# A two-layer block on eight cores: the gates of both halves brought together, the idle constants moved and split over column groups, a new order of loads

## The chip, the cores and the metric

One Trainium2 chip, all 8 cores, each with one of 8 sequences; no core talks to another. The cores lie on two dies, 0 to 3 and 4 to 7. The metric is the device time of the slowest core, in microseconds. The kernel is written instruction by instruction, with a queue and semaphores for each engine: TensorE (PE), VectorE (DVE), ScalarE (ACT), GpSimd (POOL) and SyncE (SP), which issues the loads.

## What is computed

x has 8 x 256 x 256 values (sequence, token, channel), all float32. Each of four steps is a residual with a layer norm:

```
x = LN(x + L0_attn(x))   r, i = sigmoid(x Wa'), sigmoid(x Wx'); a = exp(-8 softplus(-Lam) r)
                         h_t = a_t h_(t-1) + sqrt(1 - a_t^2) (i_t x_t)      (a scan over tokens)
x = LN(x + L0_ffn(x))    h = x down; the best 2 of 8 experts per token by x router;
                         every expert: gelu(gelu(h or 0) w1 + b1) w2 + b2, hidden sizes 128 to 512;
                         + 0.1 shared expert; up; + gelu(x) core
x = LN(x + L1_attn(x))   q, k = elu + 1, v; decayed running sums of k v and k; out = (q kv / (q k)) w_out
x = LN(x + L1_ffn(x))    silu(x W1') * (x W3'), a Hadamard transform over 1024, W2'
```

An expert that a token does not choose gets h = 0 and still adds a constant, gelu(b1) w2 + b2. These constants do not depend on x: one row of 128 values for each expert. They are called the idle constants here.

## The kernel before

A sequence is worked in two halves of 128 tokens (HALVES, index h); channels are on the partitions, in 2 groups of 128 (CT, index c). A scan of half 1 continues half 0's. All orders are written out by hand: at the end of each engine's block stands a list of calls, and the engine runs them one after the other.

The start. SP issues vectors, Wa's first half, x of half 0, Wa's second half, Wx, x of half 1, consts, then (behind a wait for part_zero) b2_rows, the second expert weights (ew2a, ew2b), dense (down, router, shared), the first expert weights ew1a, rows_sb (a broadcast of three bias vectors over the partitions), w2, ew1b, core, attn, w1, w3. gate_products(h, g) computes r (g = 0) and i (g = 1); ACT's gate() takes the tanh of them, tanhs() an exp and a tanh of the decay, root() a square root. DVE follows with square, gate_w, gated_x, step_input, scans and states, turn_y turns x + state to tokens, ln1 and ln1_end make the first norm, to_channels turns it back, copy brings it to SBUF as x1_turned. down(0) (L344) and logits(0) start the feed-forward; h_act takes the gelu of h. ACT can hold only some functions at a time; a change of set is an ACT_TABLE_LOAD, and load_table() forces one early by a dummy activation. ACT's order before is exp (start), gelu (for b1_spread), exp, sqrt, tanh, sqrt, gelu.

The feed-forward of layer 0. 20 tiles of 128 hidden units of the experts, ordered by ORDER = [3, 7, 2, 6, 1, 5, 0, 4], and one of the shared expert: first(h, t) (L381), hidden(h, t) on ACT (gelu), second(h, t) (L406) adds the tiles of an expert in one of two banks, combine(h, o) on DVE multiplies by the gate and frees the bank. DVE's routing(h, 0 to 5) finds the gates; router_bias (L1116) prepares the router's bias from rows_sb. turn_mix and up close it, core adds gelu(x) core, and a second norm follows (ln2_sum, ln2, ln2_end).

The idle constants: b1_spread is a zeroed tile of 21 x 128 columns with gelu(b1) of tile t in the last column of block t. For expert e the product with b1_spread shifted by e columns adds w2' gelu(b1) into row e of idle_bank. idle(lo, hi) (L323) does these 20 products; idle_copy brings the rows to SBUF as idle_rows. The part of a token's gates that is left (rest_tok, one less its gates), turned, multiplies idle_rows in second(h, 20).

Layer 1 follows: qkv, scans, denominators, turn_inverses, attention_out, ln3, then ff_first and ff_second with a Hadamard transform of W2 (butterflies on DVE, split_high and had_copy on ACT, hadamard on PE) spread between the other steps, and ln4.

A product of float32 is two records of MATMUL in the trace, "x2", each with a weight load (PEld).

Of the kernel before, what the change touches and what calls it, by code (L numbers as in the profile page):

```python
# [30 lines left out]
MORE = 27  # L31
OUTS = E + 1
# [6 lines left out]
COST = [1e-7 * 2 * L * h for h in HID]  # L39

# [9 lines left out]

WA = _cols(CT * D)
WX = _cols(CT * D)
DOWN = _cols(CT * L)
# [31 lines left out]
HEADS = D // HEAD  # L85
C_ID, C_HAD, C_ROWS = 0, P, 2 * P
C_HEAD = 3 * P
C_REV = C_HEAD + P + HEADS // 2
C_COST = C_REV + E
CCOLS = C_COST + E  # L90


def program(nc, x_in, weights, vectors, rows, b2_rows, consts, out):
    f32 = mybir.dt.float32
    ALU, ACT, AX = mybir.AluOpType, mybir.ActivationFunctionType, mybir.AxisListType
    seq = x_in.shape[1]
    assert seq == HALVES * P

    with ExitStack() as ctx:
# [13 lines left out]
        cst, vec = sb("consts_sb", [P, CCOLS]), sb("vectors_sb", [P, VCOLS])  # L113
        row = sb("rows_sb", [P, 2 * D + E])

        x = sb("x_turned", [P, CT, seq])
# [10 lines left out]
        b1_spread = sb("gelu_of_b1_spread", [P, NB1 + 1, P])  # L127
# [52 lines left out]
        def S2(name):  # L180
# [4 lines left out]
        vec_loaded, cst_loaded, rows_loaded = (S(n, 16) for n in ("vec_loaded", "cst_loaded", "rows_loaded"))  # L185
        x_loaded, wa_loaded = ([S(f"{n}_{i}_loaded", 16) for i in range(2)] for n in ("x", "wa"))
        wx_loaded, dense_loaded, w2_loaded, ew2a_loaded, ew2b_loaded, ew1a_loaded, ew1b_loaded, core_loaded, attn_loaded, w1_loaded, w3_loaded = (
            S(n, 16) for n in ("wx_loaded", "dense_loaded", "w2_loaded", "ew2a_loaded", "ew2b_loaded", "ew1a_loaded", "ew1b_loaded", "core_loaded", "attn_loaded", "w1_loaded", "w3_loaded"))
# [31 lines left out]
        def gate_out(h, g, c):  # L220

            n = g * CT + c
            return upto[:, n * P:(n + 1) * P] if h else bank[n][:, 0:P]
# [11 lines left out]
        def _(sp):  # L235
            def load(lo, hi, signal):
                sp.dma_start(w[:, lo:hi], weights[:, lo:hi]).then_inc(signal.sem, 16)  # L237

            def load_x(h):
                sp.dma_start(x[:, :, at(h)], x_in[:, at(h)].rearrange("(c p) t -> p c t", p=P)).then_inc(x_loaded[h].sem, 16)  # L240
# [28 lines left out]
        def _(pe):  # L269
            def gate_products(h, g):  # L270
                if g == 0:
                    pe.wait_ge(x_loaded[h].sem, 16)
                base, loaded, signal = ((WA, wa_loaded, r_z), (WX, [wx_loaded], i_z))[g]
                for c in range(CT):
                    if h == 0 and c < len(loaded):
                        pe.wait_ge(loaded[c].sem, 16)
                    for kt in range(CT):
                        col = base + (c * CT + kt) * P
                        last = pe.matmul(gate_out(h, g, c), w[:, col:col + P], x[:, kt, at(h)],  # L279
                                         start=kt == 0, stop=kt == CT - 1)  # L280
                    last.then_inc(signal[h].sem, 1)

            def keep_warm(n):

                for _ in range(n):
                    pe.matmul(bank[7][:], warm[:].broadcast_to([P, P]), warm[:].broadcast_to([P, 512]), start=True, stop=True)
# [23 lines left out]
            def idle(lo, hi):  # L310

                if lo == 0:
                    pe.wait_ge(cst_loaded.sem, 16)
# [14 lines left out]
            def turn_y(h):  # L328
                pe.wait_ge(y_ready[h].sem, y_ready[h].nth())
# [192 lines left out]

            for i in range(3):
                first(0, i)
            second(0, 0)
            second(0, 1)
            for i in range(3, 6):
                first(0, i)
            second(0, 2)
            second(0, 3)  # L530
            first(0, 6)
            first(0, 7)
            turn_y(1)
            second(0, 4)
            second(0, 5)
            core(0)
            for i in range(8, 11):
                first(0, i)
            second(0, 6)
            second(0, 7)  # L540
            for i in range(11, 14):
                first(0, i)
            for i in range(8, 12):
                second(0, i)
            turn_gates(0)
# [773 lines left out]
```

## Time and profile before

| | us |
|---|---|
| time, median of 3 runs (lowest to highest) | 91.04 (91.01 to 91.47) |
| the profiled execution | 90.8 |
| its span, slowest core (quickest core) | 89.0 (86.0) |
| PE busy in it | 76.8 (86%) |
| PE weight loads | 69.6 (78%) |
| DVE busy | 58.9 (66%) |
| ACT busy | 45.2 (51%) |
| POOL busy | 12.4 (14%) |
| loaded from HBM | 8.83 MB |

The span runs from a core's first to its last instruction; the execution's own time is that of the whole chip and includes what lies around it. All times in rows are counted from the start of a core's span. "Idle before, releaser" is what ended an engine's idle time. The profile's page is of the slowest core, core 7; where another core is meant, the row's group says so.

### The profile page before, as it was taken

What the parts mean: (1) busy time and instruction counts of PE and PEld (TensorE: products, weight loads), DVE (VectorE), ACT (ScalarE), POOL (GpSimd) and SP (SyncE); (2) the same over time, 40 slices, a digit from 0 to 9 for tenths busy, and PEclk for the clock granted to TensorE, in tenths of its full rate; (3) what the DMA queues carried; (4) which work ended last, traced back from release to release, by engine and by line L of the source; (5) the groups of instructions that cost most, each with busy time, mean ns of one, the idle gap of its engine ahead of it and who ended that gap; (6) DMA issues with size and microseconds to landing.
All of it is one profiled execution on the core that took longest, in us unless ns stands there. A gap on an engine that the chain in (4) does not pass through costs nothing.

```text
span 89.0 us, 1580 instructions; the slowest of 8 cores (86.0 to 89.0 us)
## 1 busy us (share of the span) xinstructions
PE 76.8 (86%) x544; PEld 69.6 (78%) x544; DVE 58.9 (66%) x202; ACT 45.2 (51%) x122; POOL 12.4 (14%) x25
## 2 busy tenths in 40 slices
PE   5387999916979799998998989999999999999920
PEld 2086999906969699997898769899998879999900
DVE  0662573905989989695999778179797832529650
ACT  6692999282736376799970610464313242212720
POOL 7700001303000390002000212020003010001100
PEclk9999999999999999999999999999999999999997
DMA  0889999999999991000000000000000000000101
GB/s 7 152 180 231 288 312 263 117 304 327 337 315 331 361 401 55 0 7 0 0 0 0 0 0 0 7 4 0 0 0 0 0 0 7 0 0 0 59 0 59
DMA packets 3161, 9.18 MB, mean 103 GB/s; under 512 B 457, under 2 KB 1490, under 8 KB 2642
## 3 DMA queue, kind: packets, MB, share of 16 engines
q1 hardware_dynamic: 3154, 9.09, 34.6%
q8 instruction: 4, 0.07, 0.3%
q14 instruction: 3, 0.02, 0.1%
HBM read 8.83 MB, written 0.26 MB: 102 GB/s over the span
## 4 chain that ended last, share of the span: by engine, by line
PE 54%; DVE 16%; DMA 15%; SPq 6%; issue 4%; POOL 1%; ACT 1%; DVEq 0%; POOLq 0%
PE bank L493 16%; DMA rows_sb<-in_rows 15%; PE bank L505 8%; PE bank L406 7%; PE bank L381 6%; SPq L237 4%; PE bank L447 3%; DVE w_sums L1079 3%; PE bank L480 2%; PE bank L424 2%; PE bank L337 2%; PE bank L295 2%; PE bank L344 1%; PE bank L467 1%; PE bank L353 1%
## 5 line engine op out<-in xcount | busy, mean ns | idle before, releaser
L493 PE MATMUL bank<-x_turned,weights_sb 128*128 128x128 f32 x128 | 16.0, 276 | 0.0
L493 PEld LDWEIGHTS bank<-x_turned,weights_sb 128*128 128x128 f32 x128 | 15.5, 192 | 0.4 <-ACT x_turned L653 0.2
L713 ACT ACTIVATE expert_hidden<-bank,vectors_sb 128x128 f32<-128x128 f32 x42 | 12.7, 374 | 4.4 <-PE bank L381 4.1
L406 PE MATMUL bank<-weights_sb,expert_hidden 128*128 128x128 f32 x80 | 12.2, 280 | 0.5 <-ACT expert_hidden L713 0.4
L381 PE MATMUL bank<-gelu_h,weights_sb 128*128 128x128 f32 x84 | 11.8, 277 | 0.0
L406 PEld LDWEIGHTS bank<-weights_sb,expert_hidden 128*128 128x128 f32 x80 | 10.5, 191 | 1.3 <-ACT expert_hidden L713 0.7
L381 PEld LDWEIGHTS bank<-gelu_h,weights_sb 128*128 128x128 f32 x84 | 10.8, 192 | 0.3 <-ACT gelu_h L704 0.2
L279 PEld LDWEIGHTS bank<-x_turned,weights_sb 128*128 128x128 f32 x32 | 7.0, 330 | 4.3 <-DMA x_turned<-in_x_t 3.5
L741 ACT ACTIVATE expert_hidden<-bank 128x128 f32<-128x128 f32 x16 | 4.3, 275 | 10.9 <-PE bank L493 10.8
L279 PE MATMUL bank<-x_turned,weights_sb 128*128 128x128 f32 x32 | 7.5, 430 | 2.4 <-DMA x_turned<-in_x_t 1.9
L1226 POOL TENSOR_TENSOR ln_rstd<-ln_rstd,neg_half 128x1 f32<-128x1 f32 x7 | 4.0, 567 | 38.4 <-DVE ln_rstd L893 38.4
L1020 DVE SCALAR_TENSOR_TENSOR expert_hidden<-expert_hidden,bank 128x128 f32<-128x128 f32 x16 | 4.5, 280 | 7.3 <-ACT expert_hidden L741 7.3
L505 PE MATMUL bank<-weights_sb,expert_hidden 128*128 128x256 f32 x32 | 8.6, 380 | 0.0
L447 PE MATMUL bank<-x_turned,weights_sb 128*128 128x128 f32 x48 | 6.0, 277 | 0.1
L447 PEld LDWEIGHTS bank<-x_turned,weights_sb 128*128 128x128 f32 x48 | 5.6, 192 | 0.3 <-DVE x_turned L867 0.3
L505 PEld LDWEIGHTS bank<-weights_sb,expert_hidden 128*128 128x128 f32 x32 | 5.5, 191 | 0.5
L964 DVE SCALAR_TENSOR_TENSOR mixture<-bank,gates_tok,mixture 128x128 f32<-128x128 f32 x14 | 4.8, 346 | 1.3 <-PE bank L406 1.0
L657 ACT ACT_TABLE_LOAD x4 | 5.1, 1283 | 0.8 <-PEq L1313 0.7
L1024 DVE TENSOR_TENSOR expert_hidden<-bank,expert_hidden 128x128 f32<-128x128 f32 x16 | 4.7, 291 | 0.5
L1079 DVE TENSOR_TENSOR w_sums<-weights_sb 128x1024 f32<-128x1024 f32 x4 | 4.8, 1215 | 0.0
L323 PE MATMUL bank<-weights_sb,gelu_of_b_spread 128*128 128x128 f32 x40 | 4.8, 275 | 0.0
L323 PEld LDWEIGHTS bank<-weights_sb,gelu_of_b_spread 128*128 128x128 f32 x40 | 4.6, 192 | 0.0
(153 smaller groups left out, 119.6 us busy)
## 6 DMA issues: line engine op xcount, KB each, us to landing
weights_sb<-in_weights SPq DMA_DIRECT2D x4, 1024.0 KB, 21.4
weights_sb<-in_weights SPq DMA_DIRECT2D x2, 768.0 KB, 12.9
weights_sb<-in_weights SPq DMA_DIRECT2D x2, 512.0 KB, 9.0
weights_sb<-in_weights SPq DMA_DIRECT2D x1, 384.0 KB, 17.3
consts_sb<-in_consts SPq DMA_DIRECT2D x1, 268.0 KB, 6.4
weights_sb<-in_weights SPq DMA_DIRECT2D x1, 264.0 KB, 9.6
rows_sb<-in_rows SPq DMA_DIRECT2D x1, 260.0 KB, 13.1
weights_sb<-in_weights SPq DMA_DIRECT2D x2, 128.0 KB, 3.4
```

Of the source, the lines that this page charges most:

```text
L279: last = pe.matmul(gate_out(h, g, c), w[:, col:col + P], x[:, kt, at(h)], start=kt == 0, stop=kt == CT - 1)
L323: last = pe.matmul(idle_bank[:, 0:L], b1_spread[:].rearrange("p t l -> p (t l)")[:, at_row:at_row + P], w[:, EW2[e] + j * P:EW2[e] + (j + ...
L381: pe.matmul(first_bank[n][:, 0:P], w[:, col:col + P], h_gelu[h][:], start=True, stop=True).then_inc(hid_z[h].sem, 1)
L406: last = pe.matmul(outs[n % 2][:, 0:L], hid[h][:, t, :], w[:, EW2[e] + j * P:EW2[e] + (j + 1) * P], start=j == 0, stop=j == HID[e] // P - 1)
L447: last = pe.matmul(bk[:, c * P:(c + 1) * P], w[:, col:col + P], x2_t[h][:, kt, :], start=kt == 0, stop=kt == CT - 1)
L493: last = pe.matmul(in_ring(h, j)[:, g * P:(g + 1) * P], w[:, col:col + P], x3_t[h][:, kt, :], start=kt == 0, stop=kt == CT - 1)
L505: last = pe.matmul(ff_out[h][:, 0:D], ff_hid[h][:, j, :], w[:, W2 + j * D:W2 + (j + 1) * D], start=j == 0, stop=j == FT - 1)
L657: act.activation(ser[:, 4, 0:1], of[:, :], function).then_inc(table_loaded.sem, 1)
L713: act.activation(hid[h][:, t, :], first_bank[h * NT + t][:, 0:P], ACT.Gelu, bias=b).then_inc(hid_ready[h].sem, 1)
L964: ins = dve.scalar_tensor_tensor(out=mix[h][:], in0=bk, scalar=gate_tok[h][:, ORDER[o]:ORDER[o] + 1], in1=mix[h][:], op0=ALU.mult, op1=ALU ...
L1024: dve.tensor_tensor(ff_hid[h][:, j, :], in_ring(h, j)[:, P:2 * P], ff_t[h][:, j, :], ALU.mult).then_inc(ff_ready[h].sem, 1)
L1079: dve.tensor_tensor(dst[:, :, minus, :], src[:, :, 0, :], src[:, :, 1, :], ALU.subtract if minus else ALU.add).then_inc(butterfly.sem, 1)
```

## The change

It edits the layout of the inputs, the loads, the start of layer 0, the idle constants, and the written orders of all engines.

```diff
+X0 = _cols(CT * P)
 WA = _cols(CT * D)
 WX = _cols(CT * D)
+X1_COLS = _cols(CT * P)
+CST = _cols(CCOLS)
+START_COLS = _at
 DOWN = _cols(CT * L)
...
             sp.dma_start(vec[:], vectors).then_inc(vec_loaded.sem, 16)
-            load(WA, WA + CT * P, wa_loaded[0])
-            load_x(0)
-            load(WA + CT * P, WX, wa_loaded[1])
-            load(WX, DOWN, wx_loaded)
-            load_x(1)
-            sp.dma_start(cst[:], consts).then_inc(cst_loaded.sem, 16)
+            load_start(X0, WX, x0_wa_loaded)
+            load_start(WX, CST, wx_x1_loaded)
+            load_start(CST, START_COLS, cst_loaded)
             sp.wait_ge(part_zero.sem, part_zero.nth())
             sp.dma_start(bias_part[0:E + 1, :], b2_rows).then_inc(b2_loaded.sem, 16)
-            load(W2_END, EW2_MID, ew2a_loaded)
-            load(EW2_MID, EW2_END, ew2b_loaded)
             load(DOWN, W2, dense_loaded)
             load(EW2_END, EW1_MID, ew1a_loaded)
+            load(W2_END, EW2_MID, ew2a_loaded)
+            load(EW1_MID, EW1_END, ew1b_loaded)
+            load(EW2_MID, EW2_END, ew2b_loaded)
+            load(EW1_END, UP_END, core_loaded)
             sp.dma_start(row[:], rows.partition_broadcast(P)).then_inc(rows_loaded.sem, 16)
             load(W2, W2_END, w2_loaded)
-            load(EW1_MID, EW1_END, ew1b_loaded)
-            load(EW1_END, UP_END, core_loaded)
             load(UP_END, ATTN_END, attn_loaded)
...
-        b1_spread = sb("gelu_of_b1_spread", [P, NB1 + 1, P])
+        b1_spread = sb("gelu_of_b1_spread", [P, NB1 + 1, QUAD])
...
-                    at_row = t * P + P - 1 - e
-                    last = pe.matmul(idle_bank[:, 0:L], b1_spread[:].rearrange("p t l -> p (t l)")[:, at_row:at_row + P],
-                                     w[:, EW2[e] + j * P:EW2[e] + (j + 1) * P], start=False, stop=t == NB1 - 1)
+                    at_row = t * QUAD + QUAD - 1 - e
+                    q = t % QUADS * QUAD
+                    last = pe.matmul(idle_bank[q:q + QUAD, 0:L], b1_spread[:].rearrange("p t l -> p (t l)")[:, at_row:at_row + QUAD],
+                                     w[:, EW2[e] + j * P:EW2[e] + (j + 1) * P], start=False, stop=t >= NB1 - QUADS)
...
             gate_products(0, 0)
+            gate_products(1, 0)
             gate_products(0, 1)
-            gate_products(1, 0)
             gate_products(1, 1)
-            idle(0, 9)
+            keep_warm(2)
             turn_y(0)
-            idle(9, 17)
-            idle(17, 20)
+            keep_warm(1)
             to_channels(0, x1_tok, x1_ready, x1_turn)
             down(0)
             logits(0)
-
-            for i in range(3):
-                first(0, i)
+            first(0, 0)
+            first(0, 1)
+            idle(0, 20)
+            first(0, 2)
             second(0, 0)
             second(0, 1)
...
-            act.wait_ge(spread_zero.sem, spread_zero.nth())
-            act.activation(b1_spread[:, 0:NB1, P - 1], vec[:, V_B1:V_B1 + NB1], ACT.Gelu).then_inc(b1_ready.sem, 1)
-            load_table(ACT.Exp)
             act.wait_ge(gate_bias.sem, gate_bias.nth())
             gate(0, 0, 0)
             gate(0, 0, 1)
+            gate(1, 0, 0)
+            gate(1, 0, 1)
             gate(0, 1, 0)
             tanhs(0)
             gate(0, 1, 1)
+            tanhs(1)
             root(0)
-            gate(1, 0, 0)
-            gate(1, 0, 1)
+            root(1)
             gate(1, 1, 0)
+            load_table(ACT.Gelu)
             gate(1, 1, 1)
-            tanhs(1)
-            root(1)
-            load_table(ACT.Gelu)
             h_act(0)
+            spread_gelu()
+            hidden(0, 0)
+            route_exp(0)
+            hidden(0, 1)
+            hidden(0, 2)
             idle_copy()
...
             def router_bias():
-                dve.wait_ge(rows_loaded.sem, 16)
                 dve.wait_ge(cst_loaded.sem, 16)
-                link(dve.tensor_tensor(bias_r[:, :], row[:, 2 * D:2 * D + E], cst[:, C_COST:C_COST + E], ALU.subtract))
+                link(dve.tensor_tensor(bias_r[:, :], cst[:, C_BIAS:C_BIAS + E], cst[:, C_COST:C_COST + E], ALU.subtract))
...
             decay_step(0, 0)
             decay_step(0, 1)
+            decay_step(1, 0)
+            decay_step(1, 1)
             square(0)
             gate_w(0)
+            square(1)
+            gate_w(1)
+            router_bias()
             gated_x(0)
             step_input(0)
             scans(0)
             states(0)
-            decay_step(1, 0)
-            decay_step(1, 1)
             ln1(0)
+            ln1_end(0)
             gated_x(1)
...
```

QUAD is 32 and QUADS is 4: tile t of the idle constants writes rows 32 (t mod 4) to 32 (t mod 4) + 31 of the bank, so each expert has four partial rows, one in each quarter, and rest_tok now repeats its 8 values in each quarter. x is no tile of its own any more; it is loaded with the weights, each partition's part in one piece. The router's bias is a part of the constants.

Behind this, PE's list mixes first and second tiles in a new way: up(0) follows turn_mix(0) after first(1, 5) alone (before: first(1, 4) to (1, 6)), to_channels(0) of x2 stands before first(1, 17) (before: 19), second(1, 0) and (1, 4) stand between the products of qkv(0), and ff_second starts earlier. On DVE, routing(0) is done in one piece behind scans(1), ahead of butterflies(0, 0); routing(1, 0 to 3) stand ahead of ln2_sum(0), and queries(0) ahead of combine(1, 0). On ACT, had_cast, route_gate(1), the splits and some copies are moved by a few places. On POOL, x1_plus_bias(1) moves behind numerator(0).

## Rows read from the trace of the kernel before

**Rows 1.** The cores: us from first to last instruction, mean granted clock.

```profile
core 5: 88.9 us, clock 0.992
core 6: 86.0 us, clock 0.991
core 7: 89.0 us, clock 0.993
```

**Rows 2.** Line L344 (down), PE, on cores 7, 5 and 6: ns, first and last start.

```profile
L344 PE MATMUL bank<-x_turned,weights_sb x8: 275/275/348, 20.7 to 33.6; 128*128 128x128 f32 x8
...
L344 PE MATMUL bank<-x_turned,weights_sb x8: 275/275/348, 20.6 to 33.5; 128*128 128x128 f32 x8
...
L344 PE MATMUL bank<-x_turned,weights_sb x8: 275/275/348, 17.8 to 30.7; 128*128 128x128 f32 x8
```

**Rows 3.** Busy time by stretches, core 7; last come clock, DMA share, GB/s.

```profile
20.70:85.10 64.40, 62.02 (x464) 56.93 (x464) 47.84 (x161) 30.17 (x93) 7.13 (x11) 1.00 0.20 73
```

**Rows 4.** Timeline, core 7: start, us, engine, line, instruction, idle time before it and releaser.

```profile
26.37 1.10 PE L424 MATMUL bank<-weights_sb,gelu_x_turned 128*128 128x256 f32 x4 [0.53 <-issue]
...
41.58 0.44 PE L337 MATMUL bank<-consts_sb,x_tok 128*128 128x128 f32 x2 [0.43 <-DVE x_tok L897]
...
51.99 1.13 PE L480 MATMUL bank<-weights_sb,attn_turned 128*128 128x256 f32 x4 [0.39 <-DVE attn_turned L1014]
```

**Rows 5.** Timeline, core 7, ahead of down(0).

```profile
19.96 0.17 DVE L1116 TENSOR_TENSOR bias_router<-rows_sb,consts_sb 128x8 f32<-128x8 f32 x1 [2.07 <-DMA rows_sb<-in_rows]
```

**Rows 6.** Timeline, core 6: x + state and the turn behind it.

```profile
13.39 0.42 DVE L887 TENSOR_TENSOR x_plus_state<-state,x_turned 128x256 f32<-128x256 f32 x1
...
13.87 0.44 PE L331 MATMUL bank<-consts_sb,x_plus_state 128*128 128x128 f32 x2
```

**Rows 7.** Core 7: GB/s in 40 slices, loads (KB, us to landing), one issue.

```profile
GB/s 7 152 180 231 288 312 263 117 304 327 337 315 331 361 401 55 0 7 0 0 0 0 0 0 0 7 4 0 0 0 0 0 0 7 0 0 0 59 0 59
...
x_turned<-in_x_t SPq DMA_DIRECT2D x1, 128.0 KB, 6.0
...
weights_sb<-in_weights SPq DMA_DIRECT2D x1, 384.0 KB, 17.3
...
rows_sb<-in_rows SPq DMA_DIRECT2D x1, 260.0 KB, 13.1
...
3.07 0.43 SPq L240 DMA_DIRECT2D x_turned<-in_x_t  x1
```

**Rows 8.** Timeline, core 5: gates, tables, root and x + state of half 0.

```profile
6.27 6.78 PE L279 MATMUL bank<-x_turned,weights_sb 128*128 128x128 f32 x32 [3.28 <-DMA x_turned<-in_x_t]
7.59 0.37 ACT L670 ACTIVATE tanh_r<-bank,half_gate_bias 128x128 f32<-128x128 f32 x1 [1.55 <-PE bank L279]
...
9.23 0.37 ACT L670 ACTIVATE tanh_i<-bank,half_gate_bias 128x128 f32<-128x128 f32 x1 [0.49 <-PE bank L279]
...
9.81 0.40 ACT L663 ACTIVATE tanh_a<-decay_step 128x256 f32<-128x256 f32 x1
...
11.78 0.42 ACT L674 ACTIVATE root_a<-square_a 128x256 f32<-128x256 f32 x1
12.21 1.28 ACT L670 ACT_TABLE_LOAD   x1
...
13.46 0.42 DVE L887 TENSOR_TENSOR x_plus_state<-state,x_turned 128x256 f32<-128x256 f32 x1
```

**Rows 9.** Timeline, core 7: the idle constants.

```profile
12.96 2.17 PE L323 MATMUL bank<-weights_sb,gelu_of_b_spread 128*128 128x128 f32 x18
...
15.18 2.62 PE L323 MATMUL bank<-weights_sb,gelu_of_b_spread 128*128 128x128 f32 x22
```

**Rows 10.** Timeline, core 7: turn_mix(0) and up(0).

```profile
36.97 0.33 PE L429 MATMUL bank<-consts_sb,mixture 128*128 128x128 f32 x1
...
37.84 0.60 PE L433 MATMUL bank<-weights_sb,mixture_turned 128*128 128x256 f32 x2
```

**Rows 11.** Busy time by stretches, core 1, columns as in rows 3.

```profile
17.40:20.20 2.80, 0.00 (x0) 0.02 (x1) 0.72 (x3) 1.71 (x3) 0.71 (x1) 1.00 0.95 277
21.20:24.60 3.40, 3.40 (x17) 3.25 (x16) 3.07 (x9) 1.72 (x7) 0.00 (x0) 0.50 0.95 328
```

More of the change, by code:

```diff
@@ L82, with program @@
 VCOLS = V_DEC + CT
[L85 to L93, printed above, removed]
+def program(nc, start, weights, vectors, rows, b2_rows, out):
     f32 = mybir.dt.float32
     ALU, ACT, AX = mybir.AluOpType, mybir.ActivationFunctionType, mybir.AxisListType
-    seq = x_in.shape[1]
-    assert seq == HALVES * P
+    seq = HALVES * P
+    assert tuple(out.shape) == (seq, D)
     with ExitStack() as ctx:
@@ L222, in gate_out @@
             n = g * CT + c
-            return upto[:, n * P:(n + 1) * P] if h else bank[n][:, 0:P]
+            return (upto[:, c * P:(c + 1) * P] if g else turn[1 - c][:, 0:P]) if h else bank[n][:, 0:P]
         def piece(q):
@@ L285, in keep_warm @@
                 for _ in range(n):
-                    pe.matmul(bank[7][:], warm[:].broadcast_to([P, P]), warm[:].broadcast_to([P, 512]), start=True, stop=True)
+                    pe.matmul(outs[1][:], warm[:].broadcast_to([P, P]), warm[:].broadcast_to([P, 512]), start=True, stop=True)
             def hadamard(q):
@@ L521, in _ @@
             logits(0)
-            for i in range(3):
-                first(0, i)
+            first(0, 0)
+            first(0, 1)
+            idle(0, 20)
+            first(0, 2)
             second(0, 0)
             second(0, 1)
-            for i in range(3, 6):
-                first(0, i)
+            first(0, 3)
+            first(0, 4)
             second(0, 2)
-            second(0, 3)
+            turn_y(1)
+            first(0, 5)
+            core(0)
+            second(0, 4)
+            second(0, 5)
@@ L531, in _ @@
             first(0, 6)
             first(0, 7)
[L533 to L538, printed above, removed]
+            second(0, 3)
+            first(0, 8)
             second(0, 6)
             second(0, 7)
-            for i in range(11, 14):
+            for i in range(9, 12):
                 first(0, i)
-            for i in range(8, 12):
-                second(0, i)
-            turn_gates(0)
@@ L546, in _ @@
-            second(0, 12)
-            first(0, 14)
-            first(0, 15)
-            to_channels(1, x1_tok, x1_ready, x1_turn)
-            first(0, 16)
-            second(0, 13)
+            second(0, 8)
+            first(0, 12)
+            second(0, 9)
+            second(0, 11)
+            turn_gates(0)
+            to_channels(1, x1_tok, x1_ready, x1_turn)
+            second(0, 10)
+            first(0, 13)
+            second(0, 12)
+            for i in range(14, 17):
+                first(0, i)
@@ L552, in _ @@
+            for i in range(13, 16):
+                second(0, i)
             first(0, 17)
             first(0, 18)
-            second(0, 14)
-            second(0, 15)
             down(1)
+            second(0, 16)
+            second(0, 17)
             first(0, 19)
+            logits(1)
             first(0, 20)
-            for i in range(16, 19):
-                second(0, i)
-            first(1, 0)
-            first(1, 1)
-            logits(1)
+            second(0, 18)
+            for i in range(3):
+                first(1, i)
@@ L579, in _ @@
             qkv(0, 1)
+            second(1, 0)
+            second(1, 4)
             qkv(0, 0)
+            attention_residual(0)
             qkv(0, 2)
-            for i in range(8):
-                second(1, i)
-            attention_residual(0)
+            second(1, 1)
+            second(1, 5)
+            second(1, 2)
+            second(1, 3)
+            second(1, 6)
+            second(1, 7)
+            denominators(0)
             second(1, 8)
-            denominators(0)
-            for i in range(9, 12):
-                second(1, i)
@@ L589, in _ @@
             hadamard(0)
             turn_inverses(0)
-            for i in range(12, 16):
+            for i in range(9, 13):
                 second(1, i)
+            second(1, 14)
+            second(1, 13)
+            second(1, 15)
             attention_out(0)
@@ L608, in _ @@
             to_channels(1, x2_tok, x2_ready, x2_turn)
+            ff_second(0, 0)
             ff_first(0, 4)
@@ L657, in load_table, with spread_gelu @@
                 act.activation(ser[:, 4, 0:1], of[:, :], function).then_inc(table_loaded.sem, 1)
+            def spread_gelu():
+                act.wait_ge(spread_zero.sem, spread_zero.nth())
+                act.activation(b1_spread[:, 0:NB1, QUAD - 1], vec[:, V_B1:V_B1 + NB1], ACT.Gelu).then_inc(b1_ready.sem, 1)
             def tanhs(h):
@@ L794, in _ @@
             hidden(1, 4)
-            route_exp(1)
-            for i in range(5, 18):
+            g1(1)
+            for i in range(5, 19):
                 hidden(1, i)
-            had_cast()
             route_gate(1)
-            for i in range(18, 21):
-                hidden(1, i)
+            hidden(1, 19)
+            hidden(1, 20)
             exps(0, k_z, 1, k_low, k_exp)
@@ L1154, in _ @@
             butterflies(1, 1)
-            for i in range(5, 9):
-                combine(0, i)
-            for i in range(3):
-                routing(1, i)
+            combine(0, 5)
+            routing(1, 0)
+            combine(0, 6)
+            routing(1, 1)
+            combine(0, 7)
+            combine(0, 8)
+            routing(1, 2)
+            routing(1, 3)
             ln2_sum(0)
-            routing(1, 3)
             ln2(0)
@@ L1170, in _ @@
             key_sums(0)
+            queries(0)
             combine(1, 0)
-            queries(0)
-            combine(1, 1)
             split_low(0)
@@ L1176, in _ @@
             values(0)
+            combine(1, 1)
             combine(1, 2)
```

177 lines of the change are left out of this document (86 added, 91 removed).

## The prediction

> **What bounds the kernel now.** Read the spans of the cores first, because the metric is the slowest one. Core 7 takes 89.0 us, core 6 only 86.0 us [rows 1]. Then find, for each core, the first product of down(0) (L344), where the dense part of layer 0's feed-forward begins: 20.7 us on core 7, 20.6 on core 5, 17.8 on core 6 [rows 2]. Subtract: 68.3, 68.3 and 68.2 us. From down(0) on, these cores need the same time, and what separates quick from slow is when down(0) starts. I call that moment D.
>
> Behind D the kernel is a TensorE stream. In the table by stretches, PE is busy for 62.0 of the 64.4 us from 20.7 to 85.1 [rows 3]; the 3.9 us left of the span are the end norm and the store. DVE (47.8) and ACT (30.2) lie below it. So an edit behind D costs what it adds to PE, less what it fills of PE's waits. PE's waits there are 2.4 us in all. The timeline names the larger ones: 0.53 for core(0) at 26.37 (the releaser reads "issue"; the core weights, issued near 9 us, need 17.3 us to land [rows 7]), 0.43 for the second norm and 0.39 for the attention output [rows 4]. The rest, some 1 us, is in pieces under 0.4.
>
> Before D, the timeline of core 7 says what ended last: router_bias (L1116) sits in DVE's queue ahead of the copy of x1 and waits 2.07 us, until 19.96, for rows_sb [rows 5], whose broadcast takes 13.1 us to land [rows 7]; the copy and down(0) follow. Core 6 has its rows in time, and its D is set by the chain of gates, root, scan and norm; its y is done at 13.39 + 0.42 = 13.81 [rows 6].
>
> **The start: a new D.** rows_sb no longer holds D up, since the router's bias comes with the constants. What is late next is the gate chain, and the change makes it longer. I build it on T2, the landing of wx_x1.
>
> T2: x of half 1 is now part of the second large load. Before, that x landed at 3.07 + 6.0 = 9.05 [rows 7]. The bytes ahead of it are 15 + 393 + 393 KB = 801 KB. By the page's GB/s line (2.225 us a slice: 16, 338, 401, 514 KB) 801 KB had moved by 6.9 us [rows 7]. So T2 lies between 6.9 and 9.05; five loads, two of them in 512-byte pieces, become two that are issued 1.4 us earlier, so I take 7.3, near the lower end. x0_wa must land by T2 - 1.7 = 5.6 for this; on core 5 the first products, which need x of half 0 and the first piece of WA, started at 6.27 [rows 8], where three small loads stood in place of this one.
>
> Gates: on core 5 the first tanh starts 1.32 us behind the first product (6.27 to 7.59), and two column groups later the first tanh_i follows (9.23), 0.82 each [rows 8]. After T2, PE does two groups of half 1 and then those of half 0's input gate: the first tanh_i of half 0 starts at T2 + 1.32 + 2 x 0.82 = T2 + 3.0. From there to root_a took 2.55 us (9.23 to 11.78), one table load of 1.28 among it; tanhs(1) now stands ahead of the root, two instructions, each with a step of some 0.3 (tanh_a starts at 9.81, and the load of Sqrt's table can't start before) [rows 8]: +0.6, so 3.15. From root_a to the end of x_plus_state: 11.78 to 13.88, 2.1. From there to D on core 6: 13.81 to 17.8, less the 0.17 of router_bias, 3.8 [rows 2, 5, 6]. Sum: D = T2 + 3.0 + 3.15 + 2.1 + 3.8 = T2 + 12.1 = **19.4 us**, against 20.7 on core 7 and 17.8 on core 6. The slow cores gain 1.3 us; the quick ones lose about as much. Bounds: 19.0 with T2 at 6.9, 20.3 with 8.2.
>
> Costed at nothing here: the Gelu table load and the return to Exp that are removed from ACT's start (on core 5 the first tanh still waited 1.55 us for PE [rows 8], so they were hidden). keep_warm(2) and (1) lie in PE's free time: the gates end near T2 + 5.1 = 12.4, two warm products of 512 columns take 2 x 2 x 4 x 0.11 = 1.8 us, and y is ready at 15.6; without that cover each would cost 0.9. idle() leaves this place, where it stood ahead of turn_y; on the slow cores the wait for rows hid that. Tables: after Sqrt, Tanh brought a load (12.21 on core 5) [rows 8]; gate(1, 1, 0) now stands between Sqrt and Gelu, so I expect a fourth table load and not three. It costs nothing: counted from root_a of half 0, two loads of 1.28, two roots, two gates and the dummy are done at about + 4.2, and gated_x(1), behind ln1_end(0) in DVE's queue, can't start before + 4.7. If this cover were gone, it would be 1.28.
>
> **Behind D: the idle constants.** 20 tiles of two records, 40 in all, ran in 2.17 us per 18 records and 2.62 per 22 [rows 9], 4.8 with edges, in time that was free. Now they stand behind first(0, 1), in PE's dense stream, with the bias product (two records, 0.22). The trace has no product on a quarter of the array's columns, so I bound it: no overlap, 40 x 0.11 = 4.4; four at a time, 1.1. I take half, 2.2: the two records of one tile write the same 32 rows of the bank and must follow each other, so only the last record of one tile and the first of the next can run together. Records step by 0.11, and the last one of a stream lasts 0.28 (2.17 less 17 steps); two changes between full and quarter columns, each with an emptied pipe, cost up to 0.17 each, 0.3. Sum: X = 2.2 + 0.2 + 0.3 = **2.7 us**, bounds 1.3 and 4.9.
>
> By the Trainium skill (TensorEngine Tiling (Array Packing), Theoretical Speedup and Key Properties) a dimension of 32 gives up to 4x, and changing the tiling mode drains the engine. By the first X would be 1.6; the second speaks against the change, as it is paid twice. No row of this trace shows either.
>
> Their waits: ew2b is needed at the ninth tile, near D + 2.8 = 22.2. It is now behind 3.98 MB, and the page's line had moved 4.12 MB by 20.0 with the slow rows among it [rows 7]. Nothing. b1_ready waits for spread_gelu behind h_act(0), done at D + 1.3, before PE comes at D + 1.6. Behind PE in that wait are only hidden tiles. rows_sb is now needed only by x1_plus_bias, and its slow landing delays w2: butterflies(0, 0) comes near D + 8, w2 near 25.
>
> **Behind D: the waits.** core_loaded is now ahead of rows and w2 (4.37 MB instead of 5.68), so near 21: 0.53 gone. The early piece for a hidden tile, some 0.3, is covered by the idle products. The norm's wait (0.43, and 0.1 behind it): eleven tiles (2.4 us) now stand between up(0) and the turn and four behind it, and routing(1, 3) is ahead of ln2_sum: 0.5 gone. Against this, up(0) follows its turn after one tile instead of three, while the copy between them takes 0.7 (turn_mix at 36.97, up at 37.84 [rows 10]): +0.35. In attention queries(0) is ahead of combine(1, 0), but one product fewer covers it: 0.1 gone. Balance: -0.53 - 0.3 - 0.5 - 0.1 + 0.35 = **-1.1 us**; bounds -1.6 and -0.5. The other reorderings (tiles of ff_second, splits, ln4) swap work on engines with slack; the tail keeps second(1, 5), the residual and second(1, 6) between the last gate and the last product: 0.
>
> **The sum.** 19.4 + (85.1 - 20.7 = 64.3) - 1.1 + 2.7 + 3.9 = 89.2 us of span on the slowest core. The profiled execution took 90.8 with a span of 89.0, so 1.8 around it: 91.0. It lies 0.24 below the median of the runs, 91.04, so in those terms the forecast is **91.2 us**. What a measurement can tell from no change is about 0.5%, 90.6 to 91.5.
>
> **Rivals.**
> 1. The column groups do not overlap. PE then does the 4.4 us in full where nothing covers them: +2.2, **93.4 us**, slower. It decides from X above 3.3. For it: nothing in the trace shows overlap between products; against: the PE records already overlap load and product, so the engine holds more than one operand. Chance 0.20.
> 2. The groups overlap fully and the large loads land at the byte curve. X = 1.6, D = 19.0, waits 0.4 shorter: 91.2 - 1.1 - 0.4 - 0.4 = **89.3 us**, nearer 89.8 with only two of the three. For it: the page's reading of four. Chance 0.28.
> 3. The granted clock falls before D. Core 1 shows it: PE idle from 17.4 to 20.2, then half the clock (1.2 of 2.4 GHz) from 21.2 to 24.6 [rows 11]. Three short stretches of work stand before D in the new order with idle time around them. Half the clock for 3.4 us is 1.7 us of work; on core 1 part of it was hidden by waits that are gone now: +1 to 1.7, **92.5 us**. Against: the change adds warm products just there. Chance 0.10.
> 4. The sum as it stands, own range 90.3 to 92.1: chance 0.42, of which 0.08 below 90.6, 0.24 in between and 0.10 above 91.5.
>
> Faster: 0.28 + 0.08 = 0.36. Same: 0.24. Slower: 0.20 + 0.10 + 0.10 = 0.40. The range 89.5 to 93.2 leaves out about half of rivals 1 and 2's far halves, 0.2.
>
> **What would show it.** Down(0) between 19.0 and 20.3 on all cores, their spans within 1 us of each other; no DMA wait at router_bias; four table loads before the first hidden tile; 40 records at L323 that span 2 to 3 us behind the first two hidden tiles; PE busy about 64.5 us behind D; core(0) without a wait. Wrong if L323 spans over 4 us (rival 1) or under 1.7 (rival 2), if a half-clock stretch stands behind D (rival 3), or if the first products wait past 6 us for x0_wa or past 8 for wx_x1.

## The result, and the profile after

The changed kernel took **92.38 us** (median of 4 runs, 91.95 to 92.95) beside 91.03 us for the kernel before (4 runs, 90.93 to 91.47): a ratio of 1.0155, with a 95% interval from 1.010 to 1.021. It is 1.35 us slower; the forecast was 91.2, 0.2 us slower. The profiled execution took 92.95 us, with a span of 91.2, so that 1.75 us lie around the span. Ratios in this document leave out slow runs (over 1.5% above the fastest of the same kernel, or with one die late at a lower clock); medians take in all runs.

The page of its slowest core, core 5, lines of parts 2, 5 and 6 (granted clock in tenths, GB/s in 40 slices of 2.28 us, one group, three loads with KB and us to landing):

```profile
PEclk9999999985569999999999999999999999999999
...
GB/s 6 189 187 257 303 315 310 297 149 253 342 352 359 392 176 0 0 7 0 0 0 0 0 0 0 7 4 0 0 0 0 0 0 7 0 0 5 53 0 58
...
L665 ACT ACT_TABLE_LOAD x3 | 3.8, 1283 | 0.8 <-PEq L1319 0.7
...
weights_sb<-in_start SPq DMA_DIRECT2D x2, 384.0 KB, 5.9
weights_sb<-in_weights SPq DMA_DIRECT2D x1, 384.0 KB, 12.8
...
rows_sb<-in_rows SPq DMA_DIRECT2D x1, 256.0 KB, 15.0
```

The first line is the news: the granted clock falls in slices 9 to 12 (0.8, 0.5, 0.5, 0.6), about 18 to 27 us. The same line of the page before, of core 7:

```profile
PEclk9999999999999999999999999999999999999997
```

The core weights land in 12.8 us where they took 17.3, while the rows take 15.0 where they took 13.1 [rows 7]; only POOL waits for the rows now (4.2 us, at bias_up_core), and nothing ahead of D. The cores, and line L349 (down) on cores 5, 6 and 7, in the form of [rows 1] and [rows 2]:

```profile
core 2: 87.8 us, clock 0.955
core 3: 88.7 us, clock 0.956
core 4: 87.7 us, clock 0.955
core 5: 91.2 us, clock 0.963
core 6: 89.9 us, clock 0.960
core 7: 89.8 us, clock 0.958
```

```profile
L349 PE MATMUL bank<-x_turned,weights_sb x8: 275/348/552, 20.6 to 35.8; 128*128 128x128 f32 x8
...
L349 PE MATMUL bank<-x_turned,weights_sb x8: 275/348/553, 19.4 to 34.4; 128*128 128x128 f32 x8
...
L349 PE MATMUL bank<-x_turned,weights_sb x8: 275/348/551, 19.7 to 34.3; 128*128 128x128 f32 x8
```

Every core has a clock near 0.96, where the three cores of [rows 1] had 0.99. D is 20.6 on core 5, as late as on the slow cores before [rows 2], and 18.4 to 20.7 over all eight. The rest behind D is no longer one number: 70.6 on core 5, but 69.3 on core 2, whose D is 18.45; it was 68.3 before.

Timeline of core 5, PE, ACT's tables and one DVE line: start, duration, engine, line, instruction, and in brackets the idle time before it and what ended it.

```profile
6.10 2.08 PE L282 MATMUL bank<-weights_sb 128*128 128x128 f32 x8 [3.11 <-DMA weights_sb<-in_start]
...
8.51 4.99 PE L282 MATMUL bank<-weights_sb 128*128 128x128 f32 x24 [0.34 <-DMA weights_sb<-in_start]
...
13.34 1.28 ACT L685 ACT_TABLE_LOAD   x1
13.34 1.89 PE L289 MATMUL bank<-warm 128*128 128x512 f32 x4
...
13.85 0.16 DVE L1119 TENSOR_TENSOR bias_router<-weights_sb 128x8 f32<-128x8 f32 x1
...
14.63 0.72 ACT L685 ACTIVATE root_a<-square_a 128x256 f32<-128x256 f32 x2
...
15.37 1.28 ACT L681 ACT_TABLE_LOAD   x1
...
16.89 0.41 PE L336 MATMUL bank<-weights_sb,x_plus_state 128*128 128x128 f32 x2 [1.66 <-DVE x_plus_state L890]
17.05 1.28 ACT L665 ACT_TABLE_LOAD   x1
17.14 1.03 PE L289 MATMUL bank<-warm 128*128 128x512 f32 x2
...
19.46 0.54 PE L342 MATMUL bank<-weights_sb,x_tok 128*128 128x128 f32 x2 [1.30 <-DVE x_tok L900]
...
20.61 1.19 PE L349 MATMUL bank<-x_turned,weights_sb 128*128 128x128 f32 x4 [0.61 <-DVE x_turned L870]
...
23.30 0.64 PE L317 MATMUL bank<-bias_part,weights_sb 128*128 128x128 f32 x2
...
23.87 2.36 PE L326 MATMUL bank<-weights_sb,gelu_of_b_spread 128*32 128x128 f32 x40
...
26.16 0.63 PE L386 MATMUL bank<-gelu_h,weights_sb 128*128 128x128 f32 x2
...
28.19 1.03 PE L429 MATMUL bank<-weights_sb,gelu_x_turned 128*128 128x256 f32 x4
```

router_bias (L1119) no longer waits, against 2.07 us in [rows 5]. Between the gates and down(0) PE stands idle for 1.66, 1.30 and 0.61 us in spite of the warm products, and then the dense stream begins at half the clock. core(0) (L429) has no bracket any more (0.53 in [rows 4]). Busy time by stretches, core 5, columns as in [rows 3]:

```profile
13.30:19.70 6.40, 3.44 (x12) 1.29 (x11) 4.30 (x13) 5.42 (x9) 0.57 (x1) 1.00 0.98 275
...
19.70:26.50 6.80, 6.19 (x57) 5.19 (x56) 5.13 (x22) 1.33 (x5) 0.72 (x1) 0.50 0.97 286
```

Ahead of the fall PE was busy for 3.44 of 6.40 us; then the clock is at 0.50 (1.2 of 2.4 GHz) for 6.8 us, 5.9 of them behind D. Such a stretch of 6.8 us stands on all eight cores. It starts between 14.9 and 19.7, and what it costs grows with the part of it behind D: 3.4 us of it on cores 2 and 4 with a rest of 69.3 to 69.4, 4.5 on core 7 with 70.05, 5.9 on core 5 with 70.55.

**Two theories** were to be told apart. *A*: the half clock makes the kernel slower, and at full clock the change would gain. *B*: the idle constants in the dense stream (X) make it slower, and the clock is a minor matter. A third question was whether the old wait for rows_sb was worth removing at all.

### The profile page after: what moved, and what is told of

Its sections match the earlier page's. It is cut to its first block, busy times and chain, and to the rows that moved or that the text cites. A ratio compares the mean times of both kernels' runs of the same rounds, so it can differ in the third digit from the quotient of the medians.

```text
span 91.2 us, 1581 instructions; the slowest of 8 cores (87.7 to 91.2 us)
## 1 busy us (share of the span) xinstructions
PE 78.6 (86%) x550; PEld 68.7 (75%) x550; DVE 59.2 (65%) x202; ACT 41.7 (46%) x118; POOL 9.6 (11%) x25
## 4 chain that ended last, share of the span: by engine, by line
PE 63%; DVE 17%; DMA 7%; ACT 5%; issue 2%; POOL 1%; SPq 1%; DVEq 0%
PE bank L498 16%; PE bank L510 8%; PE bank L411 8%; DMA weights_sb<-in_start 7%; PE bank L386 6%; PE bank L282 3%; PE bank L452 3%; PE bank L326 3%; DVE w_sums L1083 2%; PE bank L342 2%; PE bank L429 2%; PE bank L485 2%; PE bank L349 2%; PE bank L298 2%; PE bank L358 2%
## 5 line engine op out<-in xcount | busy, mean ns | idle before, releaser
L724 ACT ACTIVATE expert_hidden<-bank,vectors_sb 128x128 f32<-128x128 f32 x42 | 13.1, 374 | 7.4 <-PE bank L386 7.0
L498 PE MATMUL bank<-x_turned,weights_sb 128*128 128x128 f32 x128 | 16.1, 276 | 0.0
L498 PEld LDWEIGHTS bank<-x_turned,weights_sb 128*128 128x128 f32 x128 | 15.5, 192 | 0.9 <-ACT x_turned L661 0.6
L386 PE MATMUL bank<-gelu_h,weights_sb 128*128 128x128 f32 x84 | 13.2, 287 | 0.0
L386 PEld LDWEIGHTS bank<-gelu_h,weights_sb 128*128 128x128 f32 x84 | 11.6, 201 | 0.4 <-issue 0.4
L282 PEld LDWEIGHTS bank<-weights_sb 128*128 128x128 f32 x32 | 6.6, 314 | 5.3 <-DMA weights_sb<-in_start 5.3
L282 PE MATMUL bank<-weights_sb 128*128 128x128 f32 x32 | 7.1, 410 | 3.5 <-DMA weights_sb<-in_start 3.5
L452 PE MATMUL bank<-x_turned,weights_sb 128*128 128x128 f32 x48 | 6.2, 275 | 0.0
L289 PE MATMUL bank<-warm 128*128 128x512 f32 x8 | 5.0, 731 | 0.9 <-DVE warm L1095 0.9
L452 PEld LDWEIGHTS bank<-x_turned,weights_sb 128*128 128x128 f32 x48 | 5.8, 192 | 0.0
L681 ACT ACTIVATE tanh_r<-bank,half_gate_bias 128x128 f32<-128x128 f32 x4 | 1.5, 368 | 6.0 <-PE bank L282 6.0
## 6 DMA issues: line engine op xcount, KB each, us to landing
weights_sb<-in_weights SPq DMA_DIRECT2D x1, 384.0 KB, 12.8
```

Source lines behind the costliest of these rows:

```text
L282: last = pe.matmul(gate_out(h, g, c), w[:, col:col + P], x[h][:, kt, :], start=kt == 0, stop=kt == CT - 1)
L289: pe.matmul(outs[1][:], warm[:].broadcast_to([P, P]), warm[:].broadcast_to([P, 512]), start=True, stop=True)
L386: pe.matmul(first_bank[n][:, 0:P], w[:, col:col + P], h_gelu[h][:], start=True, stop=True).then_inc(hid_z[h].sem, 1)
L452: last = pe.matmul(bk[:, c * P:(c + 1) * P], w[:, col:col + P], x2_t[h][:, kt, :], start=kt == 0, stop=kt == CT - 1)
L498: last = pe.matmul(in_ring(h, j)[:, g * P:(g + 1) * P], w[:, col:col + P], x3_t[h][:, kt, :], start=kt == 0, stop=kt == CT - 1)
L724: act.activation(hid[h][:, t, :], first_bank[h * NT + t][:, 0:P], ACT.Gelu, bias=b).then_inc(hid_ready[h].sem, 1)
```

## The experiments

**Clock: two more warm products ahead of turn_y, one more behind it** (the changed kernel otherwise).

```diff
-            keep_warm(2)
+            keep_warm(4)
             turn_y(0)
-            keep_warm(1)
+            keep_warm(2)
```

> The changed kernel with keep_warm(4) ahead of turn_y(0) instead of 2 and keep_warm(2) behind it instead of 1, so that PE idles less before down(0). If the half-clock stretch of 6.8 us that starts at 15 to 20 us on every core costs time, it is gone or shorter here, down(0) starts at the same moment or up to 0.5 us later, the time from down(0) to the end falls from 69.3 to 70.6 us to 68.5 to 69.0 on all cores, and the time falls by 1.0 to 1.5 us. Rival (the added products are the cost, the clock hides behind waits): the stretch may go, but the time falls by under 0.4 us.

Measured: 90.07 us (10 runs), ratio to before 0.990 [0.987, 0.994]. The changed kernel stood at 1.0155: the 0.025 between them is **2.3 us**. Core 5: the timeline of PE, then busy time in two stretches:

```profile
16.37 0.41 PE L336 MATMUL bank<-weights_sb,x_plus_state 128*128 128x128 f32 x2 [0.57 <-DVE x_plus_state L890]
16.61 1.89 PE L289 MATMUL bank<-warm 128*128 128x512 f32 x4
18.94 0.44 PE L342 MATMUL bank<-weights_sb,x_tok 128*128 128x128 f32 x2 [0.44 <-DVE x_tok L900]
19.99 0.68 PE L349 MATMUL bank<-x_turned,weights_sb 128*128 128x128 f32 x4 [0.61 <-DVE x_turned L870]
...
21.68 0.39 PE L317 MATMUL bank<-bias_part,weights_sb 128*128 128x128 f32 x2
21.99 1.30 PE L326 MATMUL bank<-weights_sb,gelu_of_b_spread 128*32 128x128 f32 x40
23.22 0.49 PE L386 MATMUL bank<-gelu_h,weights_sb 128*128 128x128 f32 x2
```

```profile
12.62:19.00 6.38, 5.37 (x15) 2.05 (x14) 4.28 (x13) 5.58 (x9) 0.57 (x1) 1.00 0.99 318
...
19.50:26.50 7.00, 6.50 (x79) 5.92 (x80) 6.03 (x29) 3.18 (x12) 0.77 (x1) 1.00 1.04 360
```

The same four products of down(0) span 0.68 us instead of 1.19, and the 40 idle records 1.30 instead of 2.36. No core has a half-clock stretch ahead of its last microseconds, and the rest behind D is 68.05 to 68.3 on all eight. From down(0) to core(0) it is 5.11 us here (19.99 to 25.10) and 7.58 in the changed kernel (20.61 to 28.19): the whole 2.5 us by which the rests differ lies in this stretch. Theory A held, by more than the 1.0 to 1.5 us expected.

**Idle constants left out** (the changed kernel without the 20 tiles; the bias product stays, and the output lacks their part of the constants).

```diff
-                pe.matmul(idle_bank[:, 0:L], ..., bias_part[:], start=True, stop=False)
+                pe.matmul(idle_bank[:, 0:L], ..., bias_part[:], start=True, stop=True).then_inc(idle_z.sem, 1)
                 ...
+                return
```

> The changed kernel without the 20 products of the idle constants (the bias product stays); this part of the computation, the hidden part of the constants of experts that a token does not choose, is left out. If the products cost what they span (1.3 us at full clock, 2.4 at half), the slowest cores gain 2.0 to 2.4 us and the quick ones 1.3, and the time falls by about 2. If they were mostly hidden behind ACT, which is then late with the hidden tiles, the gain is under 1 us.

Measured: 91.23 us, ratio 1.002 [0.998, 1.006]: 1.2 us less than the changed kernel, where 2 had been expected. Its half-clock stretch is still there (3.4 us on core 4, 6.8 on the others), so the products are not what brings the clock down. At half the clock they span 1.3 to 2.4 us, according to how far the stretch reaches; without them PE does other work at half the clock in that time. So theory B holds for a part only: the products cost some 1.2 us, but the run before gave back 2.3 with them in place.

**Idle constants over the full width** (the changed kernel, each product on all 128 columns).

```diff
-                    last = pe.matmul(idle_bank[q:q + QUAD, 0:L], ...[:, at_row:at_row + QUAD],
+                    last = pe.matmul(idle_bank[:, 0:L], ...[:, at_row:at_row + P],
```

> The changed kernel with the idle constants at the same place, but written over all 128 columns as before (no column groups). If the groups overlap as the trace shows (40 records in 1.3 us at full clock, 2.4 at half), the full form takes 4.4 us at full clock and up to 6 with a part at half clock, so the time grows by 3.0 to 3.6 us, less what busier columns give back by raising the clock earlier. Rival: the gain of the groups comes only from the shorter weight load and the place in the stream, and the difference is under 2 us.

Measured: 95.54 us, ratio 1.052 [1.047, 1.058], 3.2 us above the changed kernel. The half-clock stretch stayed, 6.8 us on seven cores and 3.4 on core 3. On core 0 it ends at 22.8, and the timeline of PE shows:

```profile
22.36 4.84 PE L325 MATMUL bank<-weights_sb,gelu_of_b_spread 128*128 128x128 f32 x40
```

The 40 records span 4.84 us, as much as in the kernel before (2.17 + 2.62 = 4.79 [rows 9]). So the column groups buy 3.5 us of PE time, and a quarter-width record steps by 1.03 / 39 = 0.026 us at full clock (the 1.30 less the last record's 0.27), against 0.11.

**Router's bias alone** (the kernel before, with the bias in the constants; nothing else is changed).

```diff
-                dve.wait_ge(rows_loaded.sem, 16)
-                link(dve.tensor_tensor(bias_r[:, :], row[:, 2 * D:2 * D + E],
+                link(dve.tensor_tensor(bias_r[:, :], cst[:, C_BIAS:C_BIAS + E],
```

> The kernel before with one edit: the router's bias comes with the constants, so router_bias no longer waits for rows_sb. If the reading of the start is right (a slow core's down(0) waits only for the rows), down(0) starts near 18.6 us on all cores (y done 13.8, plus 3.8, plus what idle(0, 9) delays turn_y), the 68.3 us behind it stay or grow by at most 0.9 because core(0) then waits longer for its weights, and the time falls by 1.0 to 2.0 us, to 89.0 to 90.0. Rival: another wait stands right behind the rows (PE's clock, the weights ew1a at 16.9, core at 26.3), the PE stream shifts by less than 0.7 us and the time falls by under 0.5.

Measured: ratio 0.998 [0.991, 1.006], no gain where 1.0 to 2.0 us had been expected. It rests on the two quickest of ten runs (90.1 and 91.3). The median of all ten is 92.5 us (up to 93.6), against 90.95 before, 1.5 us slower. In the other eight runs the latest cores have a mean clock of 0.96 to 0.98, and in the profiled one (92.65) this comes from 3.4 us at half the clock on cores 2, 5 and 7, shown below for core 7. So I take the 1.5 us for this kernel's own doing, but the ratio does not show it. D fell to 17.9 on core 7 (20.7 in [rows 2]) and lay between 17.9 and 19.8 over all eight. What came in its place on core 7, in the timeline of DVE and PE and in a stretch:

```profile
22.64 1.22 DVE L1080 TENSOR_TENSOR w_sums<-weights_sb 128x1024 f32<-128x1024 f32 x1 [1.85 <-DMA weights_sb<-in_weights]
...
24.25 0.44 PE L332 MATMUL bank<-consts_sb,x_plus_state 128*128 128x128 f32 x2 [1.61 <-DVE x_plus_state L888]
...
27.19 1.86 PE L425 MATMUL bank<-weights_sb,gelu_x_turned 128*128 128x256 f32 x4 [2.05 <-issue]
```

```profile
27.40:30.80 3.40, 3.40 (x14) 3.05 (x14) 1.96 (x10) 1.11 (x3) 1.12 (x2) 0.50 1.00 330
```

The butterflies of the attention weights wait 1.85 us for w2, x_plus_state of half 1 stands behind them on DVE, and turn_y(1) waits for that; then core(0) waits for its weights. w2 lands at 22.6 as before, the core weights at 27.1 where they landed at 26.3; it is PE that comes sooner. Two waits of 1.6 and 2.05 us are followed by a half-clock stretch of 3.4 us. The wait for rows_sb had kept PE back until both loads were nearly in. Cores 1, 3, 4 and 6, which had no turn_y(1) wait, kept a rest of 68.2 to 68.5. All this is read from the one profile; how the two quickest runs went is not shown.

**The same with the loads and the butterflies moved** (core weights and ew1b ahead of the rows and w2, butterflies(0, ...) behind ln1_end(1)).

```diff
+            load(EW1_END, UP_END, core_loaded)
+            load(EW1_MID, EW1_END, ew1b_loaded)
             sp.dma_start(row[:], rows.partition_broadcast(P)).then_inc(rows_loaded.sem, 16)
             load(W2, W2_END, w2_loaded)
-            load(EW1_MID, EW1_END, ew1b_loaded)
-            load(EW1_END, UP_END, core_loaded)
```

> e1_bias_only with the load of core ahead of ew1b, rows_sb and w2, and with butterflies(0, 0) and (0, 1) behind ln1_end(1) on DVE, so that neither core(0) nor states(1) waits for a late load. If those two waits (1.6 and 2.1 us on the slow cores of e1) and the half clock behind them ate the gain of the earlier down(0), then down(0) stays at 18 to 20 us, the time behind it is 67.5 to 68.3 us on every core, and the time is 1.2 to 2.2 us below the kernel before. Rival (DVE, which has its work pushed together, becomes the limit): waits of PE for combine or hidden tiles take their place and the gain is under 0.5 us.

Measured: 90.52 us, ratio 0.994 [0.990, 0.998], some 0.5 us below the kernel before where 1.2 to 2.2 had been expected. Both waits are gone and so is the half clock; D is 17.8 to 19.5. But the DVE work I had put behind ln1_end(1) made PE wait 1.74 us at L407 (a second() product) near 32 us on every core, here core 7, and the rest is 69.3 to 69.5:

```profile
33.49 0.68 PE L407 MATMUL bank<-weights_sb,expert_hidden 128*128 128x128 f32 x4 [1.74 <-DVE mixture L965]
```

The earlier D brought a gain only with the loads and the butterflies moved (the change reorders the loads too); the edit alone had none. Which of the two moves counts was not tried.

**Half 0 first** (the kernel with more warm products, but gates, tanh, root and scan in the old order: half 0 to its root before half 1; one warm product ahead of turn_y, two behind; on DVE, half 1's decay steps, square and gate_w stand behind half 0's scan).

```diff
             gate_products(0, 0)
-            gate_products(1, 0)
             gate_products(0, 1)
+            gate_products(1, 0)
             gate_products(1, 1)
-            keep_warm(4)
+            keep_warm(1)
...
+            gate(0, 1, 0)
+            tanhs(0)
+            gate(0, 1, 1)
+            root(0)
             gate(1, 0, 0)
             gate(1, 0, 1)
-            gate(0, 1, 0)
-            tanhs(0)
-            gate(0, 1, 1)
+            gate(1, 1, 0)
+            gate(1, 1, 1)
             tanhs(1)
-            root(0)
             root(1)
-            gate(1, 1, 0)
             load_table(ACT.Gelu)
-            gate(1, 1, 1)
...
```

> e2_more_warm with the old order of the start on PE, ACT and DVE: the gates, tanhs and root of half 0 first, then those of half 1 (exp, sqrt, exp again, sqrt, gelu), and keep_warm(1) and (2). If the new order costs the 2.3 us on the way to down(0) that the step from the gates to the root showed, down(0) comes at 17.3 to 18.5 us instead of 18.8 to 20.0, and the time falls by 1 to 1.7 us against e2 (up to 0.7 is given back, since h_act(0) waits for root(1) and its tables). Rival: the tables of half 1 now stand in the way of h_act(0) for 2 us or more, and the time is that of e2 or above.

Measured: **88.97 us** (4 runs, three of 88.6 to 89.2 and one of 97.3), ratio 0.979 [0.971, 0.987], the best of all: below both kernels. The timeline of PE on core 6:

```profile
5.03 6.29 PE L282 MATMUL bank<-weights_sb 128*128 128x128 f32 x32 [2.05 <-DMA weights_sb<-in_start]
11.16 1.03 PE L289 MATMUL bank<-warm 128*128 128x512 f32 x2
13.16 0.41 PE L336 MATMUL bank<-weights_sb,x_plus_state 128*128 128x128 f32 x2 [0.98 <-DVE x_plus_state L891]
...
15.84 0.44 PE L342 MATMUL bank<-weights_sb,x_tok 128*128 128x128 f32 x2 [0.55 <-DVE x_tok L901]
16.89 0.68 PE L349 MATMUL bank<-x_turned,weights_sb 128*128 128x128 f32 x4 [0.61 <-DVE x_turned L871]
```

Where the gates ran without a break, down(0) starts 11.5 to 12.0 us behind the first gate product; with the new order (the kernel with more warm products) it takes 13.0 to 14.0. D is 16.6 to 18.2. The rest is 68.4 to 68.6 on seven cores (0.37 us more waiting ahead of the first expert tile, because root(1) and a table load stand before the first gelu) and 70.0 on core 6, the slowest, which has one more wait of 1.07. The clock is full although there are as many warm products as in the changed kernel (three behind the gates). The two waits ahead of turn_y and of the norm's turn are 0.98 and 0.55 us on core 6 where they were 1.66 and 1.30 on core 5 of the changed kernel; on core 3 the first is 1.45, with a full clock too.

**x of half 1 as a load of its own, ahead of Wx** (with more warm products).

```diff
-            load_start(X0, WX, x0_wa_loaded)
-            load_start(WX, CST, wx_x1_loaded)
+            load_start(X0, X1_COLS, x0_wa_loaded)
+            load_start(X1_COLS, WX, x1_loaded)
+            load_start(WX, CST, wx_loaded)
```

> e2_more_warm with x of half 1 as a load of its own, ahead of Wx, so that the gates of half 1 wait for 128 KB instead of 384 KB. If down(0) stands at the landing of wx_x1 plus 12.1 us (8.5 us on core 5 of the changed kernel, not the 7.3 forecast), the products run on without a break behind the first group and down(0) comes 0.3 to 1.0 us earlier on the cores that had a break; the time falls by 0.2 to 0.8 us against e2. Rival (the first load x0_wa sets the start, or one more load is as dear as the break): no change within 0.3.

Measured: 90.33 us, ratio 0.991 [0.987, 0.995], no different from 0.990 without it. The break behind the first gate group is gone on every core, and the quick cores gain (D 17.7 on cores 4 and 7). The slowest core does not: on core 2 the first load itself was late, and D was 20.60 with no break at all (timeline of PE, core 2):

```profile
6.90 6.57 PE L283 MATMUL bank<-weights_sb 128*128 128x128 f32 x32 [3.92 <-DMA weights_sb<-in_start]
```

**Three tables** (with more warm products; the Gelu table is loaded before gate(1, 1, 0), so that tanh needs no table of its own).

```diff
             root(1)
-            gate(1, 1, 0)
             load_table(ACT.Gelu)
+            gate(1, 1, 0)
```

> e2_more_warm with load_table(Gelu) ahead of gate(1, 1, 0) instead of behind it, so that the fourth table load before the first hidden tile disappears (Tanh runs under Gelu's table). If the fourth load is hidden, as the prediction said, ACT is through 1.3 us earlier and the time stays within 0.2 us of e2. Rival (gated_x(1) or h_act(0) waited for it): 0.5 us or more is gained.

Measured: 90.24 us, ratio 0.991 [0.987, 0.995]: the same as with four. The fourth load of 1.28 us is hidden.

## Why the prediction missed the size

The time lay inside the range of 89.5 to 93.2, and slower was the likeliest of the three outcomes (0.40). But the forecast itself, the sum as it stands, said 0.2 us, and 1.35 came. That the time lay inside the range is in part luck: its upper part was there for rival 1, column groups that do not overlap, which did not come, and an X taken too large made up for half of the clock's price. By the steps, on the profiled core 5:

- **The clock: the step that failed.** The sum took PE at full clock throughout and gave rival 3 a chance of 0.10, on the ground that the change adds warm products just there. The half-clock stretch of rival 3 came on all eight cores, and it lasted 6.8 us, not the 3.4 of [rows 11]. Its price, 2.3 us by the experiment and 2.5 by the rests, lies above rival 3's 1 to 1.7. I had counted the warm products as time that fits into PE's gaps and did not add up how much PE would be idle around them: 3.57 us between the gates' end and down(0), beside the work. By the Trainium skill (TensorE: Matmul & The Clock Gate, Part 1) the penalty of the ramp at a kernel's start is under 1% of a typical kernel's span. The stretch here is a later fall, with up to 5.9 us of it in the dense stream, and the measurement gives 2.5%.
- **T2: mis-sized by 1.2.** Taken as 7.3, it was 8.5 on core 5. On this core the chain built on it held to the tenth: 8.5 + 12.1 = 20.6, and D was 20.61. The error was to read the byte curve as a landing time. By the GB/s line above, (6 + 189 + 187) x 2.28 = 871 KB had moved by 6.84 us, and 1.63 us of the next slice add 419: 1.29 MB by 8.47, when the load, which completes 0.80 MB, landed. The loads behind it shared the way. The old landing of x1, 9.05, was the nearer row. On the other seven cores it landed between 6.7 and 7.75, and D came 11.5 to 13.0 us later. On core 1, whose D of 20.72 is the latest of all, it was the first load that was late, at 6.7 where the forecast needed 5.6; its gates then ran without a break:

```profile
6.77 6.61 PE L282 MATMUL bank<-weights_sb 128*128 128x128 f32 x32 [3.79 <-DMA weights_sb<-in_start]
```

- **The quick cores** (D 18.4) beat the forecast and count for nothing: the metric is the latest of eight.
- **D as the thing that decides: half right.** The spans still follow D. That the slow cores' wait for rows could be cashed in was wrong for that edit alone: no gain by the ratio, 1.5 us slower by the median. [rows 2] showed equal rests behind D of 20.7 and of 17.8, and I took this as proof that nothing else was waiting there; in the profile of that edit PE waits for w2 and the core weights on the cores that lost. In the whole change the DMA order deals with them.
- **The start order: its loss was in the sum, not seen as one.** The + 3.0 of two more gate groups and the + 0.6 of tanhs(1) were in D. I never set them against the old order, which is some 1.8 us shorter (the middles of 13.0 to 14.0 and 11.5 to 12.0).
- **X: taken too large, by 1.2.** At full clock the step from the bias product to the next hidden tile is 23.22 - 21.68 = 1.54 us, where I had 2.7. Records of one tile do overlap: the reason for taking half was wrong, and rival 2's 1.6 was right. At half the clock the same step takes 2.86 (23.30 to 26.16), so that the 2.36 us of the records in the changed kernel, inside my "2 to 3 us", agree for the wrong reason. By the Trainium skill (TensorEngine Tiling (Array Packing), Theoretical Speedup) four column groups give up to 4x; the traces agree, with 4.79 / 1.30 = 3.7.
- **The waits behind D: right, and a little more.** PE's waits over 0.03 us there fell from 2.27 (core 7 before) to 0.70, 1.57 against a forecast of 1.1.
- **The fourth table load: right.** Loads at 13.34, 15.37 and 17.05 stand between the tanh and the first hidden tile, with one at the start, and moving one away changed nothing.
- **The signs I had named.** D within 19.0 to 20.3 and spans within 1 us: no, 18.4 to 20.7 and 3.5 us. No wait at router_bias, four loads, core(0) without a wait: yes. PE was busy for 65.9 us behind D where 64.5 was named. Three of the marks for "wrong" appeared: the half clock behind D; first products at 6.10 and 8.51, past 6 and past 8; and, on cores 2, 3 and 4, idle records that span 1.3 to 1.4 us, under rival 2's 1.7.

The account for core 5: 89.2 forecast, + 1.2 (T2), + 2.5 (clock), - 1.2 (X, 1.54 for 2.7), - 0.45 (waits), which is 91.25 against a span of 91.2. Two slips of the sum weigh nothing beside these: 85.1 - 20.7 is 64.4, not 64.3, and 3.07 + 6.0 is 9.07, not 9.05.

Open: which of PE's idle pieces decides that the clock falls. The experiments show that more work in two of them prevents it and that a shorter chain with the same number of warm calls prevents it too, no more than that.

## What to carry to other kernels

When a change moves work out of a sparse stretch ahead of a dense one, add up PE's idle time there and see whether the clock holds; three more dummy products of 512 columns (six records) were worth 2.3 us of 92. A wait that ends last may be covering others: before pricing its removal, find what each engine behind it needs next and when that lands. And with the slowest of eight cores as the metric, cost a start by the late landings of its loads, not by the curve of bytes.

## What the chip showed that I had not expected

Products on a quarter of the columns stepped by 0.026 us a record against 0.11 on all of them, although two in a row wrote the same 32 rows of the bank. The changes into and out of the quarter width cost some 0.3 us together (1.54 less 0.22 for the bias product and 40 x 0.026). A table switch cost ACT 1.29 us from the load's start to the root (13.34 to 14.63). By the Trainium skill (ScalarE: Activation LUTs, What ACT_TABLE_LOAD costs) each switch also brings a drain, 2.66 us in all; the load's own 1.28 agrees, the rest did not show here.
